# A mixture-of-experts router that lists the tokens of each expert row, in place of scattering the rows

## The diff under test

The normalized rows are also stored, in five DMAs, to a plain DRAM table `table_x` in token order. The router makes, for each tile of tokens and each of its two choices, a one-hot matrix of the row within a tile (`place`, 128x128) and a matrix that holds the token's number in the column of its tile (`holds`, 128 x tiles); PE sums the 50 products in PSUM, which gives for each expert row the number of the token that belongs there (0 for padding rows). The experts gather their rows by this list with one indirect DMA per tile. The 50 scatters and the clearing of the sorted table are gone.

```diff
@@ -1048,15 +1048,27 @@
     return buf[:, bass.ds(k, 1)]
 
 
-def normed(nc, s, name, x, out):
+def normed(nc, s, name, x, out, table=None, kept=None):
+    ready = s(name + "_ready")
     with nc.sbuf_tensor(name + "_mv", [P, T, 2], F32) as mv:
         stats(nc, s, name, x, mv)
         with nc.Block() as block:
             @block.vector
             def _(ve):
                 for t in range(T):
-                    nc.vector.tensor_scalar(out[:, t, :], x[:, t, :], mv[:, t, 0:1], mv[:, t, 1:2], ALU.subtract, ALU.mult)
+                    ins = nc.vector.tensor_scalar(out[:, t, :], x[:, t, :], mv[:, t, 0:1], mv[:, t, 1:2], ALU.subtract, ALU.mult)
+                    if kept and t % UN == UN - 1:
+                        ins.then_inc(ready, 1)
+            if kept:
+                @block.sync
+                def _(sp):
+                    for n in range(T // UN):
+                        sp.wait_ge(ready, n + 1)
+                        sp.dma_start(table[n * UN * P:(n + 1) * UN * P, :].rearrange("(t p) f -> p t f", p=P), out[:, n * UN:(n + 1) * UN, :]).then_inc(kept, 16)
 
 
 def layer0_join(nc, s, c, g):
@@ -1119,21 +1131,20 @@
         cnt_i = sb("cnt_i", [P, ne], I32)
         tno, over, sl = sb("tno", [P, tiles, ne]), sb("over", [P, tiles, ne]), sb("sl", [P, T])
         exf = sb("exf", [P, tiles])
-        ps_in, ps_all = (x.enter_context(nc.psum_tensor(f"{name}_{n}", [P, 512], F32)) for n in ("ps_in", "ps_all"))
-        dve, act, chosen, counted, made, index, sent = (s(f"{name}_{n}") for n in ("dve", "act", "chosen", "counted", "made", "index", "sent"))
+        number, token_no, at = sb("number", [P, tiles]), sb("token_no", [P, T]), sb("at", [P, 2, T], I32)
+        lo, hi = sb("lo", [P, 2, T]), sb("hi", [P, 2, T])
+        place, holds = sb("place", [P, 2, 4, P]), sb("holds", [P, 2, 4, tiles])
+        ps_in, ps_all, ps_tok = (x.enter_context(nc.psum_tensor(f"{name}_{n}", [P, 512], F32)) for n in ("ps_in", "ps_all", "ps_tok"))
+        dve, act, chosen, counted, made, placed, listed = (s(f"{name}_{n}") for n in ("dve", "act", "chosen", "counted", "made", "placed", "listed"))
+        groups = [[(t, k) for t in range(t0, min(t0 + 2, T)) for k in range(2)] for t0 in range(0, T, 2)]
         with nc.Block() as block:
             @block.gpsimd
             def _(pool):
                 fl = dict(allow_small_or_imprecise_dtypes=True)
                 nc.gpsimd.iota(eid[:], [[0, T], [1, ne]], base=0, channel_multiplier=0, **fl).then_inc(made, 1)
                 nc.gpsimd.iota(tno[:], [[1, tiles], [0, ne]], base=0, channel_multiplier=0, **fl).then_inc(made, 1)
-                for k, (slot, n) in enumerate([(q, t) for t in range(T) for q in (r.slot1, r.slot2)]):
-                    rows_n = P if n < T - 1 else TAIL
-                    if k == 0:
-                        pool.wait_ge(index, 2)
-                    nc.gpsimd.indirect_dma_start(g.sorted_x, bass.IndirectOffsetOnAxis(ap=slot[0:rows_n, n:n + 1], axis=0),
-                                                 g.xn[0:rows_n, n, :], None).then_inc(sent, 16)
-                pool.wait_ge(sent, 16 * 2 * T)
+                nc.gpsimd.iota(number[:], [[1, tiles]], base=0, channel_multiplier=0, **fl).then_inc(made, 1)
+                nc.gpsimd.iota(token_no[:], [[P, T]], base=0, channel_multiplier=1, **fl).then_inc(made, 1)
 
             @block.scalar
             def _(ac):
@@ -1145,6 +1156,12 @@
                 pe.wait_ge(chosen, 1)
                 nc.tensor.matmul(ps_in[:, 0:T * ne], c.after[:], both[:].rearrange("p t e -> p (t e)"), start=True, stop=True)
                 nc.tensor.matmul(ps_all[:, 0:T * ne], c.ones[:], both[:].rearrange("p t e -> p (t e)"), start=True, stop=True).then_inc(counted, 1)
+                for n, group in enumerate(groups):
+                    pe.wait_ge(placed, n + 1)
+                    for w, (t, k) in enumerate(group):
+                        last = nc.tensor.matmul(ps_tok[:, 0:tiles], place[:, n % 2, w, :], holds[:, n % 2, w, :],
+                                                start=(n == 0 and w == 0), stop=(t == T - 1 and k == 1))
+                    last.then_inc(listed, 1)
 
             @block.vector
             def _(ve):
@@ -1167,7 +1184,7 @@
                 lk.count[0] += T
                 ve.wait_ge(dve, lk.count[0])
                 lk(v.tensor_copy(whichf[:], which[:]))
-                ve.wait_ge(made, 2)
+                ve.wait_ge(made, 4)
                 for e, k in ((one, 0), (two, 1)):
                     lk(v.tensor_tensor(e[:], eid[:], bcast(whichf[:, :, k], ne), ALU.is_equal))
 
@@ -1202,10 +1219,22 @@
                 lk(v.tensor_tensor(run[:], run[:], tot[:], ALU.subtract))
                 lk(v.tensor_tensor(run[:], run[:], bcast(base[:], T), ALU.add))
                 lk(v.tensor_tensor(pos[:], ps_in[:, 0:T * ne].rearrange("p (t e) -> p t e", e=ne), run[:].rearrange("p e t -> p t e"), ALU.add))
-                for e, slot in ((one, r.slot1), (two, r.slot2)):
+                lk(v.tensor_tensor(token_no[:], token_no[:], c.valid[:], ALU.mult))
+                for k, (e, slot) in enumerate(((one, r.slot1), (two, r.slot2))):
                     lk(v.tensor_tensor(e[:], e[:], pos[:], ALU.mult))
                     lk(v.tensor_reduce(sl[:], e[:], AX, ALU.add))
-                    v.tensor_copy(slot[:], sl[:]).then_inc(index, 1)
+                    lk(v.tensor_copy(slot[:], sl[:]))
+                    lk(v.tensor_single_scalar(at[:, k, :], slot[:], P - 1, ALU.bitwise_and))
+                    lk(v.tensor_copy(lo[:, k, :], at[:, k, :]))
+                    lk(v.tensor_single_scalar(at[:, k, :], slot[:], 7, ALU.arith_shift_right))
+                    lk(v.tensor_copy(hi[:, k, :], at[:, k, :]))
+                for n, group in enumerate(groups):
+                    if n >= 2:
+                        ve.wait_ge(listed, n - 1)
+                    for w, (t, k) in enumerate(group):
+                        v.tensor_scalar(place[:, n % 2, w, :], c.col[:], lo[:, k, t:t + 1], None, ALU.is_equal)
+                        ins = v.tensor_scalar(holds[:, n % 2, w, :], number[:], hi[:, k, t:t + 1], token_no[:, t:t + 1], ALU.is_equal, ALU.mult)
+                    ins.then_inc(placed, 1)
 
                 lk(v.tensor_tensor(over[:], tno[:], tli[:].unsqueeze(1).to_broadcast([P, tiles, ne]), ALU.is_ge))
                 lk(v.tensor_reduce(exf[:], over[:], AX, ALU.add))
@@ -1216,6 +1245,8 @@
                 lk(v.memset(r.fresh[:], 1))
                 lk(v.tensor_tensor(exf[0:1, 2:tiles], exf[0:1, 2:tiles], over[0:1, 0:tiles - 2, 0], ALU.not_equal))
                 lk(v.tensor_copy(r.fresh[:, 2:tiles], exf[0:1, 2:tiles]))
+                ve.wait_ge(listed, len(groups))
+                v.tensor_copy(r.token[:, 0:tiles], ps_tok[:, 0:tiles])
 
 
 def experts(nc, s, c, name, g, tiles, hidden, w_in, w_out, act, b_in=None, b_out=None):
@@ -1292,12 +1323,11 @@
         @block.gpsimd
         def _(pool):
 
-            with pool.Fori(0, tiles // 2) as j:
-                for k in range(2):
-                    i = 2 * j + k
-                    pool.wait_ge(turned_s, done(i) - 2)
-                    settle(pool, c)
-                    pool.dma_start(xin[:, k, :], g.sorted_x[bass.ds(i * P, P), :]).then_inc(loaded_x[k], 16)
+            pool.wait_ge(g.route.kept, 16 * (T // UN))
+            for i in range(tiles):
+                pool.wait_ge(turned_s, i + 1)
+                nc.gpsimd.indirect_dma_start(xin[:, i % 2, :], None, g.table_x,
+                                             bass.IndirectOffsetOnAxis(ap=g.route.token[:, i:i + 1], axis=0)).then_inc(loaded_x[i % 2], 16)
 
         @block.tensor
         def _(pe):
@@ -2088,7 +2118,7 @@
     g.table_2 = dram("table_2", [T * P, D + 4])
     g.row_table, g.dr_row = dram("row_table", [SW, ROWT]), dram("dr_row", [SW, P])
     g.kept = (dram("kept_src", [P, PAIRS_G], I32), dram("kept_dr", [P, PAIRS_G]), dram("kept_tile", [1, PAIRS_G], I32), dram("kept_carry", [1, BLOCKS_G, CARRY]))
-    g.sorted_x, g.sorted_y = dram("sorted_x", [TILES0 * P, D]), dram("sorted_y", [TILES0 * P, D])
+    g.table_x, g.sorted_y = dram("table_x", [T * P, D]), dram("sorted_y", [TILES0 * P, D])
     s = Semaphores(nc)
     with ExitStack() as x:
         sb = lambda n, sh, d=F32: x.enter_context(nc.sbuf_tensor(n, sh, d))
@@ -2099,7 +2129,6 @@
         c.ones, c.ident, c.after = sb("ones", [P, P]), sb("ident", [P, P]), sb("after", [P, P])
         g.x, g.inv_deg = sb("x", [P, T, D]), sb("inv_deg", [P, T])
         constants(nc, s, c)
-        clear_sorted(nc, s, g)
 
         with ExitStack() as y:
             sb = lambda n, sh, d=F32: y.enter_context(nc.sbuf_tensor(n, sh, d))
@@ -2124,8 +2153,9 @@
             g.route = Shared()
             g.route.slot1, g.route.slot2 = sb("slot1", [P, T], I32), sb("slot2", [P, T], I32)
             g.route.w1, g.route.w2, g.route.expert = sb("w1", [P, T]), sb("w2", [P, T]), sb("expert", [1, TILES0], I32)
```

(21 more changed lines are left out.)

## What the kernel has to compute

```python
x = x + _L0_gnn_ref(xn, ..., edge_index) + _L0_mix_ref(xn[None], ...)[0]
x = x + _L0_ffn_ref(_layernorm(x, axis=-1)[None], ...)[0]
...
logits = jnp.einsum('bsd,de->bse', x, gate_w) + gate_b
probs = jax.nn.softmax(logits, axis=-1)
top_probs, top_idx = jax.lax.top_k(probs, 2)
top_probs = top_probs / jnp.sum(top_probs, axis=-1, keepdims=True)
dispatch = jnp.sum(jax.nn.one_hot(top_idx, n_experts, dtype=x.dtype) * top_probs[..., None], axis=-2)
h1 = jnp.einsum('bsd,edh->bseh', x, w1)
h2 = jnp.einsum('bsd,edh->bseh', x, w2)
expert_out = jnp.einsum('bseh,eho->bseo', jax.nn.silu(h1) * h2, w3)
return jnp.einsum('bseo,bse->bso', expert_out, dispatch)
```

## Where the time went without the edit

| | |
|---|---|
| time, median of 3 runs | 4940.26 us (4936.28 to 4940.49) |
| the profiled execution: time, span | 4931.11 us, 4929.4 us |
| PE busy; DVE; POOL | 3459.7 us (70%); 2760.6 us (56%); 2095.6 us (43%) |
| layer 0, first scatter issued, first expert load issued | 2087.41 us, 2162.22 us |
| wait of PE for the experts' first rows, both layers | 171.0 us |
| issue to landing, median: direct load of 128 rows (`e_xin`); indirect gather of 128 rows (`sage_rows`) | 2.3 us; 2.8 us |
| one expert tile of layer 0 with weights in place (its first transposes at 2302.69 and 2308.21 us) | 5.5 us |
| one `e_xin` issue on POOL; one scatter issue | 0.54 us; 0.97 us |

### Profiler output for the unedited kernel

One profiled execution on the slowest core, in us unless ns is written; L12 is line 12 of the kernel. 1 busy time (PEld: TensorE's weight loads), 2 busy tenths in 40 slices (PEclk: granted clock), 3 DMA queues, 4 the chain that ended last, 5 costly groups with the idle time before them and its releaser, 6 DMA issues. The chain is left out here.

```text
span 4929.4 us, 69595 instructions
## 1 busy us (share of the span) xinstructions
PE 3459.7 (70%) x16817; PEld 2518.4 (51%) x16817; DVE 2760.6 (56%) x9942; ACT 1241.8 (25%) x4080; POOL 2095.6 (43%) x2171
## 2 busy tenths in 40 slices
PE   0257799977999986339881647777679999953583
PEld 0124333335777773238871525666546666632583
DVE  5645766654566664401114468888758888882002
ACT  0000011101232320001110115555435555530231
POOL 1000677761666661040013027777447666612214
PEclk9979899988999996569995759898889999985796
DMA  2010233331322221033532014444244444400433
GB/s 72 0 59 21 80 103 103 103 95 50 92 85 85 85 87 29 5 116 120 169 129 61 14 41 107 106 106 107 64 125 134 124 127 127 128 25 36 128 119 122
DMA packets 241349, 430.04 MB, mean 87 GB/s; under 512 B 57074, under 2 KB 132004, under 8 KB 241062
## 3 DMA queue, kind: packets, MB, share of 16 engines
q0 software_dynamic: 96256, 252.35, 18.7%
q1 hardware_dynamic: 127528, 158.75, 10.4%
q10 hardware_dynamic: 17280, 15.74, 0.9%
HBM read 373.41 MB, written 53.23 MB: 87 GB/s over the span
## 5 line engine op out<-in xcount | busy, mean ns | idle before, releaser
L730 POOL DMA_INDIRECT sage_rows<-table_y,src_s x896 | 868.0, 969 | 965.6 <-issue 641.0
L789 PE MATMUL sage_ps<-sage_rows,sage_hot 128*128 128x257 f32 (+1 forms) x1792 | 618.5, 441 | 110.5 <-DVE sage_hot L746 52.0
L1755 POOL DMA_INDIRECT g_rows<-table_l,src_g x464 | 460.8, 993 | 417.2 <-POOLq L2064 276.1
L1785 DVE CUSTOM_DVE_ANT_0 g_junk<-g_relu,g_att,g_rows 128x64 f32<-128x64 f32 (+1 forms) x1856 | 510.5, 311 | 223.1 <-ACT g_relu L1964 217.2
L1755 POOL DMA_INDIRECT g_rows<-table,src_g x464 | 485.8, 1047 | 327.7 <-ACT g_weighted L1978 124.4
L769 DVE TENSOR_TENSOR agg<-agg,sage_ps 128x257 f32 (+1 forms) x896 | 378.0, 422 | 414.9 <-PE sage_ps L789 396.8
L1978 ACT ACTIVATE g_weighted<-g_rows,g_weight 128x65 f32<-128x65 f32 (+1 forms) x1856 | 537.6, 365 | 4.6 <-PE g_s L1910 2.6
L1895 PE MATMUL g_z<-g_rows,ident 128*128 128x256 f32 (+1 forms) x928 | 432.5, 549 | 139.3 <-DMA g_rows<-table_l,src_g 110.1
L1322 PE MATMUL e_ps_h<-e_xT,e_wi 128*128 128x128 f32 x2944 | 373.6, 287 | 78.2 <-DMA e_wi<-in_L_ffn_w_dram 39.9
L1910 PE MATMUL g_s<-g_weighted,g_hot 128*128 128x130 f32 (+1 forms) x1856 | 420.7, 353 | 5.5 <-ACT g_weighted L1978 2.6
L789 PEld LDWEIGHTS sage_ps<-sage_rows,sage_hot 128*128 128x128 f32 x1792 | 301.4, 205 | 237.7 <-DMA sage_rows<-table_y,src_s 127.5
(11 more groups left out here) (465 smaller groups left out, 5026.1 us busy)
## 6 DMA issues: line engine op xcount, KB each, us to landing
g_dr_b<-dr_row SPq DMA_DIRECT2D x232, 256.0 KB
e_wi<-in_L_ffn_w_dram SPq DMA_DIRECT2D x54, 512.0 KB, 4.4
e_xin<-sorted_x POOLq DMA_DIRECT2D x120, 128.0 KB, 2.3
sorted_y<-e_out ACTq DMA_DIRECT2D x120, 128.0 KB, 1.7
sage_rows<-table_y,src_s POOLq DMA_INDIRECT x896, 2.8
e_wo<-in_L_ffn_w_dram SPq DMA_DIRECT2D x27, 512.0 KB, 4.1
sorted_x<-clear_zero SPq DMA_DIRECT2D x1, 8192.0 KB
e_wi<-in_L_ffn_W_dram SPq DMA_DIRECT2D x16, 512.0 KB
```

The costliest lines, as they stand in the source:

```text
L730: nc.gpsimd.indirect_dma_start(rows_[:, n % BODY, 0:D], None, table, bass.IndirectOffsetOnAxis(ap=g.src_s[:, n:n + 1], axis=0)).then_inc(g ...
L789: nc.tensor.matmul(ps[n % ring][:, 0:width], hot[:, u, :], rows_[:, u, :], start=True, stop=True).then_inc(summed, 1)
L1755: nc.gpsimd.indirect_dma_start(rows_[:, slot(d) + u, :], None, table, bass.IndirectOffsetOnAxis(ap=g.src_g[:, d * DUO + u:d * DUO + u + 1] ...
L1785: ins = v.tensor_tensor_reduce(junk[:, d % 2, u * GAT_HEADS + h, :], relu[:, d % 3, u * F + h * C:u * F + (h + 1) * C], att[:, h * C:(h + ...
```

## Measured

Faster: a run takes 2.3% less time than it did.

The changed kernel took 4822.23 us (median of 4 runs, 4819.91 to 4829.01) against 4938.27 us (4 runs, 4928.21 to 4940.49): a ratio of 0.9771, 95% interval [0.9754, 0.9788], so 116 us less, and 105 to 121 by the interval. Seven later runs of the kernel before had a median of 4931.73 us (4923.75 to 4941.01); the changed kernel was not run again beside them, and against them it is 109.5 us faster.

The account below looks back on a forecast made before the run. At the three places touched, one engine or queue at a time was taken to set the pace while the rest wait at a barrier. 4940 - 24 - 100 + 8 = 4824 us; predicted 4825, 8 in 10 between 4800 and 4852.

Parts of the forecast that it names:

- The clear costs 23.6 us and nothing hides it: At the start, one 8,192 KB DMA issued at 4.56 us holds everything until 28.21 us; removing it saves 23.6 us.
- The scatter stage of 75 us in layer 0 and about 72 us in layer 1 goes: In each router, last slot list to experts' first load, with 50 GpSimd scatters: 75.1 us, about 72 in layer 1, disappears.
- The list takes about 24 us a layer: In each router, small operations, 50 pairs and products, the 4 us expert-number tail and block start replace the scatters: about 24 us.
- The product was priced at one weight load: In the list, a float32 weight load of 0.23 us gave TensorE about 13 us for 50 products, alongside the comparisons.
- The comparison was priced at 0.16 us: In the list, a 128x128 comparison takes 0.16 us, so a pair takes 0.2 to 0.35 us, 10 to 17 us in all.
- The stores of the normalized rows ahead of the gate loads cost 4 us a layer: Before each gate, 3.3 MB stored in about 9 us, partly beside the normalization; charged 4 us a layer, 8 in both.
- The gathers cost the experts nothing: In the experts, gathers land in about 2.8 us against 2.3, with buffers freed some 9 us ahead: no cost expected.
- The feared opposite: In the experts, 120 gathers come late beside weight loads, adding 1.2 us a tile, 144 us: 4968 us; slower given 0.03.
- The forecast sum: Whole kernel: 116 us saved, from 24 for the clear and 100 for the routers, less 8 for the stores.
- the routers' net gain: Both routers: scatters gone less the new list, net 50 us a layer, 100 us in both.

## Looking back

### Why the prediction was right, and which terms were off

The main cause of the gain is that work which one engine or queue did while all others stood at a barrier is gone, and what replaces it is shorter. Before, 50 indirect scatters a layer were issued by GpSimd one after another, 1.275 us apart, and from the last slot list (the rows that the router gives to the tokens) to the experts' first load it took 75.3 and 75.45 us. Now a list of tokens, built by the vector engine and PE, and the start of the experts take 30.15 and 28.7 us. That is 91.8 us in two layers; with half of the scatters left out of the kernel before, it became 72 us faster, and with the clearing of the sorted table put back into the changed kernel the rest of the change was still worth 88 us. That clear of 8,192 KB at the start is the other part: 24.2 us in the trace, 21 us in the time of the run that put it back.

- *The clear costs 23.6 us and nothing hides it.* Right: the first instruction of the next block moved from 28.21 to 4.02 us. The trace moves its 8.39 MB at 383 to 391 GB/s in the full slices. The Trainium skill, page "DMA: Bandwidth & Descriptors", section Specifications, gives about 358 GB/s as the HBM limit of a core. The Trainium skill says on the same page, section "Measured (HBM→SBUF, 128 partitions, SWDGE, issued from GpSimd)", that this is what each core gets when both cores of an HBM domain stream, and has up to 425 GB/s for loads by one core alone; this program ran on one core, and its rate lies between the two.
- *The scatter stage of 75 us in layer 0 and about 72 us in layer 1 goes.* Right, with 75.45 us in layer 1.
- *The list takes about 24 us a layer, with the pairs of comparisons at 10 to 17 us and the products alongside at 13.* Too low: 30.15 and 28.7 us, and 1.3 and 1.6 us more ahead of the last slot list, where half of the new small operations sit. The step that failed is the price of a pair of comparisons and its product: 50 of them took 23.8 us. The product was priced at one weight load, 0.23 us, "0.93 for four". But those four loads belong to two products: the gate multiplies two halves of 128 features, and each float32 product shows two weight loads and two matmuls. The 100 products of both layers show 200 of each. So a product takes 0.46 us at the granted clock of 0.50 (the 1.2 GHz level), and 50 take 23 us, not 13: PE, busy 21.28 of the 22.01 us from the first product to the last pair, sets the pace by a little. The comparison was priced at 0.16 us, the row of the identity matrix. Two rows of the same shape in the trace of the kernel before had more: 0.27 us for a "greater than" (L109), and 0.29 us for the same test for equality (L113). The new 128x128 comparison has 0.28. Why the identity's row is the short one was not tried. A pair goes by in 0.42 us on the vector engine where 0.2 to 0.35 were forecast. With the list made from each token's first choice alone, 25 pairs in place of 50, the stretch was 11.9 us shorter, 0.48 us a pair, so none of this is hidden.
- *The stores of the normalized rows ahead of the gate loads cost 4 us a layer.* Too high: 2.0 and 0.9 us. The 9 us of transfer were right, but most of it ran beside the normalization.
- *The gathers cost the experts nothing.* Right, as far as it can be measured: they land in 2.8 us, and with plain loads in their place the expert stages took 419.4 and 270.1 us, inside the 417.5 to 425.0 and 269.3 to 272.7 us of the six profiles of both kernels and their four variants. The feared opposite, gathers of padding rows that come late and add 1.2 us to every tile, did not show: PE waited for two gathers, the first of each layer.

The two rows of the same shape, from the timeline of the kernel before:

```profile
2.71 0.27 DVE L109 TENSOR_SCALAR after<-col,part 128x128 f32<-128x128 f32 x1
...
3.36 0.29 DVE L113 TENSOR_SCALAR head<-head,quadf 128x128 f32<-128x128 f32 x1
```

The forecast sum was 116 us and the medians differ by 116, and that they agree so closely is luck. Two errors of opposite sign stand behind the sum: the routers' net gain was 89 us (91.8 less 2.9) instead of 100, and the stores cost 2.9 us instead of 8. The stretches that the change touches add up to 110 us, inside the measured 105 to 121, and seven later runs of the kernel before (4931.73 us) put the gain at 109.5 us. The two profiles stand only 102 us apart because stretches that the traces show no effect of the change on came out longer in the changed kernel's: the expert stages by 6.7 us and the way from layer 0's combine to layer 1's normalization by 3.4 us, against 1.6 us less from the sort to layer 0's normalization. All of these lie inside the spread of the six profiles; the last one alone took from 1948 to 1965 us.

### What to carry to other kernels

A scatter followed by contiguous loads can be turned into an inverse list and a gather: the scatter's issue stood alone on the path at 1.275 us each, while about the same issue (0.94 us), as a gather two tiles ahead of its use, is hidden behind PE. When a new operation is priced from a row of the profile, take the count of the row apart first (the "x4" of the gate were two products, not four), and look at the neighbouring rows of the same shape before the cheapest is used. When an effect is below the spread of the runs, compare the length of the stage it belongs to over several profiles, not the total times.

### What was not expected of the hardware

The vector engine's rows on the two new operations and PE's on the product, both layers (ns min/median/max):

```profile
L1235 DVE TENSOR_SCALAR r_place<-col,r_lo x100: 274/280/288, 2065.6 to 4482.2; 128x128 f32<-128x128 f32 x100
```

```profile
L1236 DVE TENSOR_SCALAR r_holds<-r_number,r_hi,r_token_no x100: 300/306/311, 2065.8 to 4482.4; 128x64 f32<-128x64 f32 x50, 128x56 f32<-128x56 f32 x50
```

```profile
L1162 PEld LDWEIGHTS r_ps_tok<-r_holds,r_place x200: 285/334/339, 2067.4 to 4483.8; 128*128 128x128 f32 x100
L1162 PE MATMUL r_ps_tok<-r_holds,r_place x200: 419/421/476, 2067.4 to 4483.8; 128*128 128x64 f32 x50, 128*128 128x56 f32 x50
```

The operation on 64 columns with two per-partition scalars takes longer (306 ns) than the one on 128 columns with one (280 ns), and the next one starts 0.22 us after it, against 0.20 us. The Trainium skill, page "VectorE: DVE Perf Modes", section "The TRN2 errata — SBUF-src ops pay a fixed extra latency per instruction", gives 58 cycles plus one per element at 0.96 GHz without a faster mode, and half a cycle per element or less with one. Without one that makes an estimate of 0.19 us for 128 columns and 0.13 us for 64. The first agrees with the 0.20 us from start to start; the second does not. With a faster mode 128 columns would take at most 0.13 us by the Trainium skill's formula, again an estimate, and the 0.20 us do not bear that out. The normalization's operations have two scalars as well and 256 columns: 25 of them take 8.16 us, 0.33 us each, and the form without a faster mode gives an estimate of 0.33 us. So of the three it is the short operation with two scalars that departs from it; what makes it longer was not tried.

Two stretches of the changed kernel (length, then busy time and instructions of PE, PEld, DVE, ACT and POOL, then granted clock, DMA share, GB/s): from the first comparison to the last pair, and from the first product to the last pair.

```profile
2065.50:2089.40 23.90, 21.28 (x94) 20.34 (x94) 21.74 (x102) 0.00 (x0) 0.00 (x0) 0.50 0.00 0
2067.39:2089.40 22.01, 21.28 (x94) 20.34 (x94) 19.89 (x93) 0.00 (x0) 0.00 (x0) 0.50 0.00 0
```

Both engines are near their limit. The vector engine is busy for 21.74 of 23.90 us, and once the first group of four pairs is ready, PE is busy for 21.28 of 22.01 us against the vector engine's 19.89, so PE is the one that holds the other up, if only by a little. PE was granted half of its clock through all of it (0.50, the 1.2 GHz level), as in the gate ahead of it.
